# Query tiles of 80 and 116 with causal rows in the stacks, q/k low parts by GpSimd, and the final sum ahead of the division

**Profiler page.** How to read it: one execution, slowest core, us unless ns; L and a number is a source line. 1 busy time by engine, 2 the same in 40 slices (tenths; PEclk the granted TensorE clock), 3 DMA queues, 4 the chain that set the end, 5 groups by cost and what they waited for, 6 DMA issues and landing times.

```text
span 1794.3 us, 48133 instructions
## 1 busy us (share of the span) xinstructions
PE 1625.1 (91%) x15648; PEld 1471.3 (82%) x15648; DVE 1473.4 (82%) x3174; ACT 1016.9 (57%) x2109; POOL 599.6 (33%) x647
## 2 busy tenths in 40 slices
PE   6667999999999999999999999999999999999874
PEld 6656888888888888888888888888888888888764
DVE  4556888889988888899888888998888889988843
ACT  0243666556656665566566655665666556656441
POOL 1132343334323433343234333432343334322220
PEclk9878999999999999999999999999999999999887
DMA  5234345444444454444444545444345444443411
GB/s 204 95 100 133 106 145 152 146 144 126 125 139 112 139 149 145 143 129 123 140 111 138 150 146 148 126 121 141 103 144 150 146 143 126 126 118 104 118 34 36
DMA packets 130894, 229.79 MB, mean 128 GB/s; under 512 B 34878, under 2 KB 113312, under 8 KB 119840
## 3 DMA queue, kind: packets, MB, share of 16 engines
q1 hardware_dynamic: 130848, 229.18, 43.1%
HBM read 149.22 MB, written 65.03 MB: 119 GB/s over the span
## 4 chain that ended last, share of the span: by engine, by line
PE 49%; issue 15%; DVE 13%; DMA 9%; ACT 5%; POOL 3%; SPq 2%; DVEq 1%; ACTq 0%; POOLq 0%
PE dense L542 11%; PE dense L756 6%; DMA g<-shares 5%; PE value_bank L706 3%; DVE g_hi L1193 3%; DVE g_lo L1196 3%; PE score L638 2%; PE dense L725 2%; PE score L605 2%; PE far L725 2%; PE far L638 2%; PE score L634 2%; SPq L419 2%; PE far L670 2%; DMA shares<-sums 2%
## 5 line engine op out<-in xcount | busy, mean ns | idle before, releaser
L1315 POOL TENSOR_SCALAR_AFFINE_SELECT e_far<-e_far 128x512 f32<-128x512 f32 x256 | 169.0, 660 | 524.1 <-ACT e_far L936 524.0
L936 ACT ACTIVATE e_far<-far 128x392 f32<-128x392 f32 x352 | 166.3, 501 | 123.1 <-PE far L670 123.0
L1307 POOL TENSOR_TENSOR x_lo<-x_raw,x_hi 128x1176 fp32r<-128x1176 f32 x62 | 165.8, 2695 | 203.1 <-ACT x_hi L871 203.1
L1112 DVE TENSOR_REDUCE negmax<-score 98x2 f32<-98x392 f32 (+1 forms) x384 | 199.0, 551 | 18.6 <-PE score L638 18.6
L1300 POOL TENSOR_TENSOR rstd<-shifted,minus_half 98x4 f32<-98x4 f32 x64 | 75.0, 1172 | 416.6 <-DVE shifted L1064 416.6
L1112 DVE TENSOR_REDUCE negmax<-far 98x2 f32<-98x392 f32 (+1 forms) x384 | 203.2, 556 | 5.7 <-PE far L638 0.4
L1321 POOL TENSOR_SCALAR_AFFINE_SELECT e_near<-e_near 68x272 f32<-68x272 f32 x256 | 201.1, 785 | 0.0
L756 PE MATMUL dense<-g_hi,sign 128*128 128x392 f32 x512 | 195.0, 381 | 0.2
L542 PE MATMUL dense<-x_hi,tok_hi 128*128 128x392 f32 x384 | 141.0, 367 | 42.6 <-DVE h L1202 32.8
L756 PE MATMUL dense<-g_lo,sign 128*128 128x392 f32 x512 | 173.6, 339 | 0.0
L946 ACT ACTIVATE xn<-dense,b,alpha 128x392 f32<-128x392 f32 x64 | 43.4, 678 | 186.4 <-PE dense L756 186.4
(11 more groups left out here) (173 smaller groups left out, 4962.7 us busy)
## 6 DMA issues: line engine op xcount, KB each, us to landing
x_raw<-x_in SPq DMA_DIRECT2D x32, 1176.0 KB, 6.0
parts_kept<-part SPq DMA_DIRECT2D x192, 196.0 KB, 2.9
q_stack<-parts_kept SPq DMA_DIRECT2D x192, 196.0 KB, 3.6
k_stack<-parts_kept SPq DMA_DIRECT2D x192, 196.0 KB, 3.4
h_kept<-h_new SPq DMA_DIRECT2D x32, 392.0 KB
g<-o_sums SPq DMA_DIRECT2D x256, 49.0 KB, 2.2
g<-shares SPq DMA_DIRECT2D x128, 98.0 KB
h_now<-h_kept SPq DMA_DIRECT2D x32, 392.0 KB
```

Of the source, the lines that this page charges most:

```text
L936: act.activation(e_far[:, i % E_SLOTS, 2 * pair:2 * pair + 2, :].rearrange("k h q -> k (h q)"), far_banks[(2 * i + pair) % 3][:, 0:2 * T], ...
L1112: dve.tensor_reduce(negmax[:, heads, 2 * image + qt], max_banks[f % 4][0:Q, 0:count * keys].rearrange("q (h k) -> q h k", h=count), AX.X, ...
L1307: pool.tensor_tensor(x_lo[:, at, :], x_raw[:, at, :], seen(x_hi[:, at, :]), ALU.subtract).then_inc(x_lo_done.sem, 1)
L1315: pool.affine_select(out=tile, in_=tile, compare_op=ALU.is_ge, fill=0.0, base=0, pattern=[[0, 4], [1, P]], channel_multiplier=-1).then_inc ...
```

**Old kernel.**

- median of 3 runs: 1788.89 us (1783.7 to 1789.19)
- profiled execution: time, span: 1796.01 us, 1794.3 us
- PE (TensorE matmul) busy: 1625.1 us, 91%
- PEld (weight load) busy: 1471.3 us, 82%
- DVE (VectorE) busy: 1473.4 us, 82%
- ACT (ScalarE) busy: 1016.9 us, 57%
- POOL (GpSimd) busy: 599.6 us, 33%
- mean granted TensorE clock: 0.973
- chain that ended last: PE 49%, issue 15%, DVE 13%, DMA 9%, ACT 5%, POOL 3%

**Task.**

```python
h = _L0_tok_ref(x, L0_tok_W)                      # patches @ W
h = h + _L0_attn_ref(_layernorm(h, axis=-1), ...)
h = h + _L0_ffn_ref(_layernorm(h, axis=-1), ...)
...
scores = jnp.einsum('bhqd,bhkd->bhqk', q, k) * scale
causal = jnp.tril(jnp.ones((t, t), dtype=bool))
scores = jnp.where(causal[None, None], scores, -jnp.inf)
att = jax.nn.softmax(scores, axis=-1)
...
h = gelu(x @ bw1.T + b1); out = h @ bw2.T + b2    # bw = mean|w| * sign(w)
```

**Modification.** Query tiles become 80 and 116 rows. The first tile keeps the mask matmul (80 keys). The second tile has none: rows 96 to 127 of both stacks now hold constants (three guard rows and 29 block rows), and a matmul over all 128 rows adds a large negative number wherever a key of the second tile lies behind its query. The block rows are built at the start by GpSimd and copied into the stacks by VectorE; the guard rows of the query stack are set back to zero for each chunk by one more load, from memory. The row maxima are held per tile, turned by two transposes, and the guard parts are 32 x 196 in place of 64 x 98. ScalarE copies the turned tokens of the q/k side to SBUF as well, and GpSimd takes their low parts from there, in place of VectorE. VectorE does the final sum (finish) ahead of the division (divide).

```diff
+LOW = 80
+HIGH = T - LOW
...
+STEP = 4
+BLOCKS = P - ROWS - GUARD
+UNIT, FALL, FLOOR = 20, 36, 17
...
-    q_stack = sb("q_stack", [ROWS + GUARD, HEADS, N], BF16)
-    k_stack = sb("k_stack", [ROWS + GUARD, HEADS, N], BF16)
-    negmax = sb("negmax", [Q, HEADS, TILES])
-    guard = sb("guard", [HEADS * TILES, GUARD, Q], BF16)
-    guard_rest = sb("guard_rest", [HEADS * TILES, Q])
+    q_stack = sb("q_stack", [P, HEADS, N], BF16)
+    k_stack = sb("k_stack", [P, HEADS, N], BF16)
+    no_guard = nc.dram_tensor("no_guard", (GUARD, HEADS, N), BF16).ap()
+    blocks_bf = sb("blocks_bf", [P, 2, T], BF16)
+    negmax = sb("negmax", [P, 2, HEADS, PER])
+    guard = sb("guard", [HEADS * PER, GUARD, T], BF16)
+    guard_rest = sb("guard_rest", [HEADS * PER, T])
...
             load_rows(n, 1, 2)
+            sp.dma_start(q_stack[ROWS:ROWS + GUARD, :, :], no_guard).then_inc(stack_loaded.sem, 16)
...
+        sp.wait_ge(const_done.sem, CONSTS)
+        sp.dma_start(no_guard, q_stack[ROWS:ROWS + GUARD, :, :]).then_inc(zeros_kept.sem, 16)
+        sp.wait_ge(zeros_kept.sem, zeros_kept.all(0))
         load_stack(0, -1)
...
+            at, bank = image * T, max_banks[f % 4]
             if r < 4:
-                qt, heads = 0, range(4 * r, 4 * r + 4)
+                heads = range(4 * r, 4 * r + 4)
+                pe.matmul(bank[0:LOW, 0:4 * LOW].rearrange("q (h k) -> q h k", h=4), w["ident_bf"][0:LOW, 0:LOW],
+                          w["mask_bf"][0:LOW, :].rearrange("q (h k) -> q h k", h=4)[:, :, 0:LOW],
+                          start=True, stop=False, skip_group_check=True)
+                for i, h in enumerate(heads):
+                    mm = pe.matmul(bank[0:LOW, i * LOW:(i + 1) * LOW], q_stack[0:ROWS, h, at:at + LOW],
+                                   k_stack[0:ROWS, h, at:at + LOW], start=False, stop=(i == 3), skip_group_check=True)
             else:
-                qt, heads = 1, range(2 * (r - 4), 2 * (r - 4) + 2)
-            keys = Q * (qt + 1)
-            bank = max_banks[f % 4][0:Q, 0:len(heads) * keys]
-            diagonal = bank.rearrange("q (h k) -> q h k", h=len(heads))[:, :, keys - Q:keys]
-            pe.matmul(diagonal, w["ident_bf"][:, :], w["mask_bf"][:, 0:len(heads) * Q].rearrange("q (h k) -> q h k", h=len(heads)),
-                      start=True, stop=False, skip_group_check=True)
-            at = image * T
-            for i, h in enumerate(heads):
-                mm = pe.matmul(bank[:, i * keys:(i + 1) * keys], q_stack[0:ROWS, h, at + qt * Q:at + (qt + 1) * Q],
-                               k_stack[0:ROWS, h, at:at + keys], start=False, stop=(i == len(heads) - 1),
-                               skip_group_check=True)
+                for i in range(2):
+                    h = 2 * (r - 4) + i
+                    mm = pe.matmul(bank[0:HIGH, i * T:(i + 1) * T], q_stack[:, h, at + LOW:at + T],
+                                   k_stack[:, h, at:at + T], start=True, stop=True)
             mm.then_inc(fill_done.sem, 1)
...
-            pe.transpose(value_bank[0:HEADS * TILES, 0:Q], negmax[:, :, :].rearrange("q h t -> q (h t)"),
-                         w["ident"][0:Q, 0:Q]).then_inc(max_turned.sem, 1)
+            pe.transpose(value_bank[0:HEADS * PER, 0:LOW], negmax[0:LOW, 0, :, :].rearrange("q h i -> q (h i)"),
+                         w["ident"][0:LOW, 0:LOW])
+            pe.transpose(value_bank[0:HEADS * PER, LOW:T], negmax[0:HIGH, 1, :, :].rearrange("q h i -> q (h i)"),
+                         w["ident"][0:HIGH, 0:HIGH]).then_inc(max_turned.sem, 1)
...
-        def split_turned(i, n):
+        def split_turned(i, n, keep=True):
             if i == 0:
+                if keep:
+                    act.wait_ge(part2_done.sem, part2_done.all(n - 1))
...
                 act.copy(xn_hi[i][:, k, :], turn_banks[i][k][:, 0:N]).then_inc(xn_hi_done[i].sem, 1)
+                if i == 0 and keep:
+                    act.copy(qk[:, k, :], turn_banks[0][k][:, 0:N]).then_inc(xn_kept.sem, 1)
...
-                qt, heads = 0, slice(4 * r, 4 * r + 4)
+                half, heads, queries, keys = 0, slice(4 * r, 4 * r + 4), LOW, LOW
             else:
-                qt, heads = 1, slice(2 * (r - 4), 2 * (r - 4) + 2)
-            count, keys = heads.stop - heads.start, Q * (qt + 1)
-            dve.tensor_reduce(negmax[:, heads, 2 * image + qt], max_banks[f % 4][0:Q, 0:count * keys].rearrange("q (h k) -> q h k", h=count),
+                half, heads, queries, keys = 1, slice(2 * (r - 4), 2 * (r - 4) + 2), HIGH, T
+            count = heads.stop - heads.start
+            dve.tensor_reduce(negmax[0:queries, half, heads, image],
+                              max_banks[f % 4][0:queries, 0:count * keys].rearrange("q (h k) -> q h k", h=count),
                               AX.X, ALU.max, negate=True).then_inc(max_done.sem, 1)
...
-                    if front and f == TURN_AT + 3:
-                        split_turned(0, n)
                 split_guard(c)
             elif ffn:
                 invert(b)
+            if late:
+                finish(c - 2)
             if ffn:
                 divide(b)
-            if late:
-                finish(c - 2)
...
-        dve.memset(k_stack[ROWS:ROWS + GUARD, :, :], 1.0).then_inc(const_done.sem, 1)
         dve.memset(values[:, :, 1, :, :], 0.0).then_inc(const_done.sem, 1)
         dve.memset(e_near[:, :, :, :], 0.0).then_inc(const_done.sem, 1)
         dve.memset(values[:, :, 0, :, DH:2 * DH], 1.0).then_inc(const_done.sem, 1)
-        dve.wait_ge(const_done.sem, const_done.count(0, 2))
+        dve.wait_ge(const_done.sem, const_done.count(0, 1))
         dve.memset(values[0:KEYS[1], :, 1, :, DH:2 * DH], 1.0).then_inc(const_done.sem, 1)
+        dve.wait_ge(blocks_made.sem, blocks_made.all(0))
+        dve.tensor_copy(blocks_bf[ROWS:P, :, :], blocks[ROWS:P, :, :]).then_inc(blocks_cast.sem, 1)
+        dve.wait_ge(blocks_cast.sem, blocks_cast.all(0))
+        for side, stack in enumerate((q_stack, k_stack)):
+            dve.tensor_copy(stack[ROWS:P, :, :].rearrange("r h (i t) -> r (h i) t", i=PER),
+                            blocks_bf[ROWS:P, side, :].unsqueeze(1).to_broadcast([P - ROWS, HEADS * PER, T])).then_inc(const_done.sem, 1)
...
+        def split_turned(n):
+
+            for k in range(KD):
+                pool.wait_ge(xn_hi_done[0].sem, xn_hi_done[0].count(n, k + 1))
+                pool.wait_ge(xn_kept.sem, xn_kept.count(n - 1, k + 1))
+                pool.tensor_tensor(xn_lo[0][:, k, :], qk[:, k, :], seen(xn_hi[0][:, k, :]), ALU.subtract).then_inc(xn_lo_done[0].sem, 1)
...
+            if front:
+                split_turned(n)
             if attend:
...
+        def make_blocks(side):
+
+            rows, sofar = blocks[ROWS:P, side, :], side * (STEP + 2)
+            pool.memset(rows[:, 0:LOW], 0.0)
+            for o in range(STEP):
+                value = 2.0 ** (UNIT - FALL * (o + 1)) if side == 0 else -2.0 ** (FLOOR - UNIT + FALL * o)
+                pool.memset(rows[:, LOW + o:T:STEP], value).then_inc(blocks_made.sem, 1)
+            pool.wait_ge(blocks_made.sem, sofar + STEP)
+            pool.affine_select(out=rows[:, LOW:T], in_=rows[:, LOW:T], compare_op=ALU.is_ge,
+                               fill=2.0 ** UNIT if side == 0 else 0.0, base=STEP * GUARD,
+                               pattern=[[1, HIGH]], channel_multiplier=-STEP).then_inc(blocks_made.sem, 1)
+            pool.wait_ge(blocks_made.sem, sofar + STEP + 1)
+            pool.affine_select(out=rows[:, LOW:T], in_=rows[:, LOW:T], compare_op=ALU.is_ge, fill=0.0,
+                               base=STEP - 1 - STEP * GUARD,
+                               pattern=[[-1, HIGH]], channel_multiplier=STEP).then_inc(blocks_made.sem, 1)
+
+        make_blocks(0)
+        make_blocks(1)
+        pool.wait_ge(blocks_made.sem, 2 * (STEP + 2))
+        pool.memset(blocks[ROWS:ROWS + GUARD, 0, :], 0.0).then_inc(blocks_made.sem, 1)
+        pool.memset(blocks[ROWS:ROWS + GUARD, 1, :], 1.0).then_inc(blocks_made.sem, 1)
```

More of the change, by code:

```diff
@@ L318, in run_chunks @@
     xn_hi_done = [event(f"xn_hi_done{i}", KD) for i in range(2)]
+    xn_kept = event("xn_kept", KD)
     xn_lo_done = [event(f"xn_lo_done{i}", KD) for i in range(2)]
@@ L325, in run_chunks @@
     parts_out = [[event(f"parts_out{side}{i}", DMA) for i in range(3)] for side in range(2)]
-    stack_loaded = event("stack_loaded", 2 * len(COMBOS) * DMA)
+    stack_loaded = event("stack_loaded", (2 * len(COMBOS) + 1) * DMA)
     v_mm_done, v_ready = event("v_mm_done", PER), event("v_ready", PER * 2)
@@ L345, in run_chunks @@
     const_done = event("const_done", 1)
-    CONSTS = 5
+    CONSTS = 6
+    blocks = qk[:, 0, :].rearrange("p (s t) -> p s t", s=2)
+    blocks_made, blocks_cast, zeros_kept = event("blocks_made", 2 * (STEP + 2) + 2), event("blocks_cast", 1), event("zeros_kept", DMA)
     def seen(x):
@@ L669, in scores_t @@
                     h = 4 * quad + 2 * pair + j
```

(12 more changed lines are left out.)

**Estimate beforehand.** VectorE was taken to set the fill stage's end, and its late sum to hold TensorE's token matmuls. 1.5 + 1.2 - 0.4 = 2.3 us over 31 chunks, 71 us; 1788.9 - 71 + 8 = 1726 us, range 1695 to 1768.

**After the run.** Faster: a run takes 3.5% less time than it did.

| | before | after |
|---|---|---|
| median of 4 runs | 1789.04 us (1783.7 to 1790.24) | 1726.12 us (1725.06 to 1727.05) |
| ratio, 95% interval | | 0.9654 (0.9633 to 0.9674) |
| profiled execution: time, span | 1796.01, 1794.3 us | 1725.83, 1724.1 us |
| mean granted TensorE clock | 0.973 | 0.973 |

A forecast was written before the change was run, and what follows sets the result against it.

The forecast's parts named there:

- The final sum: VectorE's sum, added behind the division: put first, TensorE's token matmuls nearly stop waiting for it, 1.2 us a chunk saved.
- The fill stage: TensorE makes score tiles, VectorE reduces them and sets the end: 0.94 plus about 0.6 us, together 1.5 us a chunk.
- the mask matmuls that go: Fill stage: sixteen fewer save TensorE about as much as VectorE's 1.5 us (an estimate), which only keeps TensorE ahead.
- The low parts: Two q/k low parts amid VectorE's row maxima: moved to GpSimd they save 0.94 us, done near 932, before use near 934.
- What is given back: 0.4 us a chunk for later waits, above all VectorE's own order of work (82% busy), and for guard parts of twice the width.
- wider guard parts: Guard parts of twice the width, counted within the 0.4 us a chunk given back.
- The start: GpSimd builds causal rows, VectorE copies them into 32 head-image blocks, memory round trip before the first stack load: 8 us more.
- The way to the other side: Guard-row reload ends the stack load later, or GpSimd's low parts come late: 3 us wait per chunk, 1806 us; slower 0.08.

**Why the prediction was right, and where its reasons were not.**

The time was forecast at 1726 us and measured at 1726.1 us, in a range of 1695 to 1768. The total is right; the account of the first stage behind it is not, and two errors of 9 us in the sum offset each other, so the agreement to a tenth of a us is luck.

The main cause is two savings of like size in every chunk of about 51 us. VectorE's final sum, which TensorE's token matmuls wait for, now comes ahead of the division, and the part of the chunk that ends with those matmuls is 1.28 us shorter. And the fill stage, where TensorE makes score tiles and VectorE takes their row maxima, is 1.50 us shorter, above all because sixteen mask matmuls a chunk are gone: put back alone, they cost 1.10 us of it.

Done alone, the new order of the sum gave a ratio of 0.9798 (33.9 us), the new tiles with the causal rows 0.987 (21.7 us), the low parts by GpSimd 0.9989 (nothing that can be told from zero). The product of the three is 0.966 and the whole change measured 0.9654. That does not show that the parts simply add, since the intervals are up to 0.004 to either side. By the traces they do not: the three alone save 1.65 us of a chunk (1.00, 0.83 and -0.18), the whole 2.20. The low parts pay only once TensorE has less to do in the fill stage, and with the sum still behind the division a part of what the fill stage saves is lost again in the wait for the sum (18.1 us in twelve chunks with the low parts alone on GpSimd and 16.0 with the new tiles alone, 14.1 before).

- **The final sum** was put at 1.2 us a chunk. Measured: from the turned maxima to the token matmuls 5.56 us before, 4.28 after, so 1.28 us. Row, direction and size were right. It rested on a wait of TensorE for the sum in each of 12 chunks, while the sum's own input had been ready 3 us before it.
- **The fill stage** was put at 1.5 us and measured at 1.50 us (13.71 to 12.21), but for the wrong reason. The step that failed is that VectorE sets the end of this stage, and that the mask matmuls that go only keep TensorE ahead. With the low parts alone off VectorE, which frees 0.94 us of its work, the stage was 13.61 us: VectorE waited longer for TensorE's score tiles instead, 12.2 us in twelve chunks against 5.5. With everything changed but sixteen matmuls put back, the stage was 13.31 us and the time 1763.3 us (ratio 0.9797). TensorE was the tighter of two nearly equal limits. The trace of before had it: the chain of waits through this stage lay on TensorE alone, and VectorE waited 0.45 us for a tile in the middle of it (at 929.12 us). Row maxima that follow each other closely over a few pairs do not show that VectorE sets the whole stage. What the prediction left out besides is that the smaller first tile relieves TensorE too, by some 0.5 us a chunk (eight fills of 0.29 in place of 0.35 us); no run has that alone.
- **The low parts** were put at 0.94 us. They are worth 0.10 us alone (13.71 to 13.61) and 0.49 us once the mask matmuls are gone (12.70 with the tiles alone, 12.21 with both): only then does VectorE's work count. The second figure compares kernels that differ in the sum's order too, which alone left the stage at 13.71 us. They are in time on GpSimd as forecast, in the chunk that was read 1.5 us before their first use (897.50 and 898.99).
- **What is given back** was put at 0.4 us for VectorE's order of work and wider guard parts, and is 0.58 us, for a cause that the prediction did not name: VectorE and GpSimd, at work at the same time, slow each other (GpSimd's short mask, the same instruction each time, takes from 0.42 to 1.16 us in this stretch). VectorE now reaches its rotary additions while GpSimd masks the exponentials, and the two additions of a chunk take 3.61 us in place of 1.93 (some later splits, which overlapped the masks before, got shorter: a subtraction of 784 columns went from 1596 to 1256 ns). But what TensorE waits for is mostly the other side: 0.38 us a chunk more for GpSimd's masks, one of which took 1.16 us where its counterpart had taken 0.75, and 0.24 us for VectorE's normalised tokens, 1.0 us in three chunks of twelve. With GpSimd's masks cut short in both kernels the additions took 1.14 us (after) and 1.13 (before), both waits were gone, and the part of the chunk after the token matmuls' start was the same again (31.57 and 31.67 us). The sum's new order alone already shows it: 32.35 in place of 32.00 us. Wider guard parts did rise, from about 0.25 to 0.35 us each, but this costs nothing: the sum behind them is done before TensorE wants it.
- **The start** was put at 8 us more and got 0.8 us shorter. Copying the causal rows into the stacks took 1.79 and 1.78 us on VectorE, and setting three rows of the key stack to one, which took 5.29 us, went. This error of 9 us hides that the loop brought less by the medians than forecast: 62.9 us less those 0.8, over 31 chunks, is 2.0 us a chunk where 2.3 was forecast. By the traces it is 2.20 us; the profiled execution of before was 7 us above its median, which is the difference. The kernel before took 1796.9 and 1795.4 us (medians of 13 and 9 runs) beside the experiments, near the profiled one; what makes it differ by that much stays open.
- **The way to the other side** that the prediction named, a reload of the guard rows that ends late, did not come: TensorE's waits in the kernel after show none for it. In three variants (the new tiles alone, the masks put back, short masks) it waited 2.7 to 3.5 us for that reload in twelve chunks, 0.3 us a chunk at most.

One of VectorE's slow additions, in the timeline of the kernel after, with GpSimd beside them (start us, us):

```profile
909.50 1.81 DVE L1169 TENSOR_TENSOR qk<-qk,turned 128x392 f32<-128x392 f32 x1
```

```profile
909.11 0.75 POOL L1352 TENSOR_SCALAR_AFFINE_SELECT e_near<-e_near 68x272 f32<-68x272 f32 x1
909.82 0.63 POOL L1346 TENSOR_SCALAR_AFFINE_SELECT e_far<-e_far 128x512 f32<-128x512 f32 x1
910.40 0.42 POOL L1352 TENSOR_SCALAR_AFFINE_SELECT e_near<-e_near 68x272 f32<-68x272 f32 x1
910.78 1.01 POOL L1346 TENSOR_SCALAR_AFFINE_SELECT e_far<-e_far 128x512 f32<-128x512 f32 x1
```

An addition of 0.57 us takes 1.81 us beside four back-to-back masks. The Trainium skill, in SBUF — State Buffer, SBUF: two separate sides, says that VectorE and GpSimd share a pair of SBUF ports under an exclusive lock, which a VectorE operation with two SBUF inputs needs against a GpSimd operation that reads SBUF. The traces agree with it: both operands of this addition are in SBUF, while the row maxima, which read PSUM, still follow each other every 0.95 us a pair after the change (890.66 to 891.61; 0.94 before), with GpSimd at work on x_lo the whole while (5.36 us from 890.17).

**What to carry to other kernels.**

Where two engines feed each other through a few buffers, work taken off one counts only down to the other's time: follow the chain of waits through the whole stage and look for waits in both directions, before crediting either; a few instructions in close order on one engine do not settle it. Look for a wait of the busiest engine on an operation whose own input was ready long before; an exchange of two calls in program order took 34 us off the time here. When an engine gets ahead, ask what it now runs beside: here a VectorE addition of two SBUF operands took three times as long beside GpSimd's masks (1.81 us in place of 0.57), and TensorE in its turn waited longer for the masks.

**What the runs showed of the hardware.**

- Setting 3 x 6272 bfloat16 elements to a constant took VectorE 5.29 us, while a copy of 32 x 6272 bfloat16 from a repeated row of 196 took 1.79 us.
- A mask matmul of 98 x 196 in bfloat16 lengthens a fill on TensorE from 0.17 to 0.26 us, although its own span in the profile is 0.25 us; sixteen at 0.09 us, by the spacing of starts, are 1.4 us, and 1.10 us of it was measured in the stage. By their spans they would be 4.0 us.
- The added contraction rows cost nothing here: score matmuls over 128 rows and 116 query columns follow each other as those over 96 rows and 98 columns did, 0.17 us a pair in both chains.
